# A fused AdaLN block: GpSimd's order of work, fewer dummy matmuls, and a wait at the end of TensorE's branch

## The chip, the cores and the metric

The kernel runs on one core of a Trainium2 chip. The metric is the device time of one execution in microseconds (us); a number for a kernel is the median of its runs. The engines are called as in the profile: PE (TensorE, with PEld for its weight loads), DVE (VectorE), ACT (ScalarE), POOL (GpSimd) and SP (SyncE, which here issues the DMAs). A "q" behind an engine's name (PEldq, SPq) marks what its sequencer does: branches, waits, DMA issues.

## The reference

The block takes x of 2 batches x 512 tokens x 256 channels and six modulation rows of 256 (shift, scale and gate for two halves), made from c by a small product:

```python
mod = (_silu(c) @ wmod).reshape(2, 6, 1, -1)
sa, ca, ga, sb, cb, gb = (mod[:, i] for i in range(6))
ga, gb = (sign(g) * maximum(abs(g), 0.25) for g in (ga, gb))
h = _layernorm(x) * (1 + ca) + sa
x = x + ga * linear_attention(h, Wq, Wk, Wv, Wo)
h = _layernorm(x) * (1 + cb) + sb
x = x + gb * ffn(h)
```

The attention has 16 heads of 16 channels. It applies phi(y) = elu(y) + 1 to q and k, sums k times v over the tokens of a batch (a 16 x 16 state for each head), multiplies q by that state, divides by q times the sum of k, and applies Wo. The feed-forward part has 704 hidden channels and integer weights: W = (wq - 128) * scale for gate, up and down, and down(silu(gate) * up).

## The kernel before

Everything is resident in SBUF. Tokens lie in tiles of 128: four tiles of a batch, eight in all. Every large product is made in three parts out of rounded operands: high x high, low x high and high x low, so each weight and each activation has a rounded copy ("hi") and a remainder ("lo"). ACT mostly makes the hi copies from PSUM, DVE and POOL the lo parts. Weights come from HBM untransposed and PE transposes them (128 x 128 blocks times an identity), as it does with the normalised x (`xn`) and the attention's output.

Each engine has one program, written out by hand in its order, and semaphores between engines; a wait in an engine's program holds back everything behind it on that engine. PSUM's eight banks go round in a fixed order (`psum_order`), and PE waits (`wait_free`) until a bank's former content has been read.

In order of time, on PE: dummy products of a matrix of ones (`warm_up`, in four groups, `WARM_UP = 5, 6, 1, 2` dummies; a dummy is two matmul instructions), between them the transposes of c and the first half of the modulation; the transposes of Wk and Wv (`kv_weight`); the transposes of batch 0's xn (`h_transposed(0, 0)`, line 930); those of Wq; then k and v of batch 0 (`kv_project_together`, lines 953, 957, 961), q, batch 1's h, k and v, the states (`kv_state`), q of batch 1, the attention of both batches (`attention`, `attn_transposed`, line 990), Wo's transposes (`woT`) and products, the transposes of the nine pieces of the feed-forward weights (`ffn_transposed`), and the feed-forward part.

The feed-forward part stands in a branch. If some integer weight is too wide for a rounded copy, the body with `low_weights` runs, else the shorter one:

```python
wide = pe.value_load(wide_count[0:1, 0:1])
...
with pe.If(wide < 1):
    ffn(False)
with pe.Else():
    ffn(True)
```

With the inputs here `ffn(False)` runs, so at its end PE jumps over the longer body. Behind it stands only the end of the kernel, where all engines wait for each other (line 107 of a helper in the profile).

On DVE, `phi` (line 702) makes k and q out of what ACT has left in two small rings (`exp_ring`, `inc_ring`); each adds 1 to `phi_ready`, in this order: four tiles of k and two halves of q of batch 0, then four tiles of k and two halves of q of batch 1. `clamp_gates` makes the gates between q's halves of batch 0. `output` (lines 803 and 806) scales the down product and adds x; SP stores each tile when its sum is there (`y_ready`), and then waits for all stores. Of batch 1 all four last sums are DVE's (`y_ready[1]`).

On POOL, `weight_hi(j)` (line 414) converts piece j of nine integer pieces to float (`ffn_nat_ready`); PE's `ffn_transposed(j)` and ACT's `sum_squares` (line 521, three pieces for each third of the weights) wait for them. After these come four products of Wo by a gate (line 442, `wo_gated`), for which PE's `woT` waits. `rstd_of` and `h_low` are the other things that POOL does.

On ACT, the opening runs: the modulation's copy (`mod_rows_out`), the hi copy of Wk's transposes (`hi_of`), one tile of xn (`normalise`, line 500; DVE makes the other three, line 631), the hi copy of Wv's, then h (`h_out`, line 508).

Of the kernel before, what the change touches and what calls it, by code (L numbers as in the profile page):

```python
# [20 lines left out]
B, T, C = 2, 512, 256  # L21
# [4 lines left out]
NT = T // P  # L26
NTILE = B * NT
KC = C // P
# [13 lines left out]
EXACT = 2.0 ** 12  # L42
NUM = P + HPC
FFN_FILL = range(0, 2), range(2, 6), range(6, NPIECE)
WARM_UP = 5, 6, 1, 2
H_LOW_AT = 2
H1_AT = 2
BANKS = 8
# [53 lines left out]
def adaln_block(nc, x, Wq, Wk, Wv, Wo, wq_gate, s_gate, wq_up, s_up, wq_down, s_down, c, wmod, out):  # L102
    F32, F32R, I32 = mybir.dt.float32, mybir.dt.float32r, mybir.dt.int32
    ACT, ALU, AX = mybir.ActivationFunctionType, mybir.AluOpType, mybir.AxisListType

    ctx = ExitStack()
    with ctx:
        def sb(name, shape, dt=F32):
            return ctx.enter_context(nc.sbuf_tensor(name, shape, dt))

        def sem(name):
            return ctx.enter_context(nc.semaphore(name))
# [9 lines left out]
        w_nat = sb("w_nat", [P, 4, KC, C])  # L122
# [10 lines left out]
        gates = sb("gates", [P, 2 * KC, B])  # L133
# [19 lines left out]
        wo_gated = sb("wo_gated", [P, B, KC, C])  # L153
# [27 lines left out]
        def wkv_part(buf, w):  # L181

            return buf[:, :, w * C:(w + 1) * C]

        def nat_blocks(buf, j):

            which, i = divmod(j, FW // PIECE)
            whole = buf[:, which * FW:(which + 1) * FW]
            if which < 2:
                return whole[:, i * PIECE:(i + 1) * PIECE].rearrange("p (a n) -> p a n", a=2)  # L190
            return whole.rearrange("p (d h) -> p d h", d=KC)[:, :, i * 2 * P:(i + 1) * 2 * P]
# [26 lines left out]
        def ps(*name):  # L218
            return bank[place[name][0]]

        def wait_filled(eng, *name):
            i, nth = place[name]
            eng.wait_ge(filled[i], nth)

        def fills(ins, *name):
            ins.then_inc(filled[place[name][0]], 1)
# [3 lines left out]
        w_in = [sem(f"w_in_{n}") for n in "qkvo"]  # L230
# [19 lines left out]
        gates_ready = sem("gates_ready")  # L250
# [15 lines left out]
        phi_ready = sem("phi_ready")  # L266
        v_ready = sem("v_ready")
        wo_gated_ready = sem("wo_gated_ready")
# [23 lines left out]
        y_ready = [sem("y_ready_pool"), sem("y_ready_vector")]  # L292
# [21 lines left out]
        def xn_tiles(norm, b):  # L314

            return 3 if (norm, b) == (0, 0) else NT // 2
# [71 lines left out]
        @block.gpsimd  # L388
        def _(pool):
            pool.memset(ident[:], 0.0).then_inc(const_step, 1)  # L390
            pool.memset(head_mask[:], 1.0).then_inc(const_step, 1)
            pool.memset(neg_half[:], -0.5).then_inc(const_ready, 1)
            pool.wait_ge(const_step, 2)
            pool.affine_select(out=ident[:], in_=ident[:], compare_op=ALU.not_equal, fill=1.0, base=0,
                               pattern=[[-1, P]], channel_multiplier=1).then_inc(const_step, 1)

            pool.affine_select(out=head_mask[:], in_=head_mask[:], compare_op=ALU.is_ge, fill=0.0, base=0,
                               pattern=[[-HEAD, HPC]], channel_multiplier=1).then_inc(const_step, 1)
            pool.wait_ge(const_step, 4)
            pool.tensor_scalar(ident_r[:], ident[:], 1.0, 0.0, ALU.mult, ALU.add).then_inc(const_ready, 1)  # L400
            pool.affine_select(out=head_mask[:], in_=head_mask[:], compare_op=ALU.is_ge, fill=0.0, base=HEAD - 1,
                               pattern=[[HEAD, HPC]], channel_multiplier=-1).then_inc(const_ready, 1)
            pool.wait_ge(const_ready, 3)
            pool.memset(v_tok[:, :, :, P:P + 1], 1.0).then_inc(const_ready, 1)
            def rstd_of(norm, b):
                pool.wait_ge(var_eps_ready, norm * B + b + 1)
                pool.tensor_tensor(rstd[:, b * NT:(b + 1) * NT], var_eps[:, b * NT:(b + 1) * NT], neg_half[:],  # L407
                                   ALU.pow).then_inc(rstd_ready, 1)

            def weight_hi(j):  # L410
                pool.wait_ge(ffn_in[j // (FW // PIECE)], (16, 16, 2 * 16)[j // (FW // PIECE)])
                if j == FW // PIECE - 1:
                    pool.wait_ge(ffn_tail_in, 2 * 16)
                pool.tensor_scalar(nat_blocks(ffn_nat, j), nat_blocks(w_int, j), -float(ZERO_POINT), 1.0,  # L414
                                   ALU.add, ALU.mult).then_inc(ffn_nat_ready, 1)

            def h_low(norm, b):

                i = norm * B + b
                pool.wait_ge(h_full_ready[0], i + 1)  # L420
                pool.wait_ge(h_hi_ready[0], i + 1)
                pool.tensor_tensor(act_lo[:, 0, b * T:(b + 1) * T], h_full[:, 0, :],  # L422
                                   act_hi[:, 0, b * T:(b + 1) * T].bitcast(F32), ALU.subtract).then_inc(h_lo_ready[0], 1)

            def add_residual(b, t):
                n = b * NT + t
                pool.wait_ge(y_scaled, n + 1)
                pool.tensor_tensor(y[:, n, :], y[:, n, :], x_tok[:, n, :], ALU.add).then_inc(y_ready[0], 1)  # L428

            rstd_of(0, 0)  # L430
            h_low(0, 0)
            rstd_of(0, 1)
            pool.wait_ge(pads_ready, 1)
            for j in range(NPIECE):
                weight_hi(j)
                if j == H_LOW_AT:
                    h_low(0, 1)
            pool.wait_ge(gates_ready, 1)
            pool.wait_ge(w_in[3], 16)
            for b in range(B):  # L440
                for k in range(KC):
                    pool.tensor_scalar(wo_gated[:, b, k, :], w_nat[:, 3, k, :], gates[:, k, b:b + 1], 1.0,
                                       ALU.mult, ALU.mult).then_inc(wo_gated_ready, 1)
            rstd_of(1, 0)
            h_low(1, 0)
            rstd_of(1, 1)
            for b in range(B):
                for m in range(MC):
                    if (b, m) == (0, H1_AT):
                        h_low(1, 1)  # L450
                    if b == 1 and m >= MC - NT:
                        add_residual(0, m - (MC - NT))
# [3 lines left out]
        def _(act):  # L456
# [4 lines left out]
            def mod_rows_out(part):  # L461

                act.wait_ge(mod_rows_filled, part + 1)
                act.activation(mod_rows[:, part, :], ps("mod", part)[:, 0:P], ACT.Copy).then_inc(mod_rows_copied, 1)

            def hi_of(ready, to, *use):

                wait_filled(act, *use)
                src = ps(*use)[:, :]
                if len(to.shape) == 3:  # L470
                    src = src.rearrange("p (a n) -> p a n", a=to.shape[1])
                return act.activation(to, src, ACT.Copy).then_inc(ready, 1)
# [23 lines left out]
            def normalise(norm, b):  # L496

                act.wait_ge(neg_mean_ready, norm * B + b + 1)
                for n in range(b * NT + xn_tiles(norm, b), (b + 1) * NT):
                    act.activation(xn[:, n, :], x_tok[:, n, :], ACT.Identity, bias=neg_mean[:, n:n + 1],  # L500
                                   scale=rstd[:, n:n + 1]).then_inc(xn_ready[1], 1)
# [40 lines left out]
                hi_of(ffn_hi_ready, ffn_T(ffn_hi, j), "ffnT", j)  # L542

            mod_rows_out(0)
            hi_of(w_hi_ready, wkv_part(wkv_hi, 0), "wkvT", 0)
            normalise(0, 0)
            hi_of(w_hi_ready, wkv_part(wkv_hi, 1), "wkvT", 1)
            h_out(0, 0)
            hi_of(w_hi_ready, wq_hi, "wqT", 0)
# [336 lines left out]
        def _(pe):  # L886
# [25 lines left out]
            def modulation_turned(part):  # L912

                pe.wait_ge(mod_rows_copied, part + 1)
                fills(pe.transpose(ps("mod", part)[:, P:2 * P], mod_rows[:, part, :], ident[:]), "mod", part)
# [140 lines left out]
            def ffn(with_low):  # L1056
# [24 lines left out]
                for t, m in early + [(t, m) for t in range(NT) for m in range(MC) if (t, m) not in early]:  # L1081
# [5 lines left out]
                    if m == MC - 1:  # L1087
                        fills(last, "down", 1, t)

            def warm_up(products):  # L1090
                for _ in range(products):
                    last = pe.matmul(ps("warm", 0)[:, 0:P], ones[:], ones[:], start=True, stop=True)  # L1092
                return last
# [5 lines left out]

            pe.wait_ge(ones_ready, 1)  # L1100
            warm_up(WARM_UP[0])
            pe.wait_ge(const_ready, 4)
            pe.wait_ge(cs_rows_ready, 1)
            pe.transpose(ps("mod", 0)[:, P:P + B * KC], cs_rows[:], ident[0:B * KC, 0:B * KC]).then_inc(cs_turned, 1)
            warm_up(WARM_UP[1])
            pe.wait_ge(cs_ready, 1)
            pe.wait_ge(wm_in[0], 16)
            modulation(0, range(SA, GA))
            kv_weight(0)
            modulation_turned(0)  # L1110
            warm_up(WARM_UP[2])
            kv_weight(1)
            fills(warm_up(WARM_UP[3]), "warm", 0)
            h_transposed(0, 0)
            pe.wait_ge(w_in[0], 16)
            fills(transposed(("wqT", 0), [w_nat[:, 0, o, k * P:(k + 1) * P] for k in range(KC) for o in range(KC)]), "wqT", 0)
# [93 lines left out]
```

## Time and profile before

| | us |
|---|---|
| median of 3 runs | 89.12 (88.90 to 89.19) |
| the profiled execution | 88.33 |
| its span, first to last recorded instruction | 86.52 |
| PE busy | 81.1 (94%) |
| DVE busy | 65.4 (76%) |
| ACT busy | 54.6 (63%) |
| POOL busy | 23.8 (27%) |

Times of single instructions come from the one profiled execution, counted from its span's start. The difference of 1.81 us between its time and its span lies around the recorded instructions. A matmul's end is modelled, so a row of pipelined matmuls is read by the distance between their starts. The granted clock of TensorE stands at its full value in all 40 slices of the page.

### The profile page before, as it was taken

Reading aid. Unit: us, or ns where it says so; the run is one execution under the profiler, and the core shown is the slowest. Engines: PE = TensorE matmul, PEld = TensorE weight load, DVE = VectorE, ACT = ScalarE, POOL = GpSimd, SP = SyncE. Lnnn points to the kernel's source line nnn. Section 1 sums busy time; section 2 is a strip of 40 time slices with the busy share of each in tenths; the row PEclk is TensorE's granted clock in tenths of the full one; section 3 lists DMA queues with packets and bytes.
Section 4 is the critical chain, followed back from the end, with each engine's and each line's share of the span. In section 5 each row is a group of like instructions: output and inputs, shape, how many; then the busy total and the mean of one; then the engine's idle time right before and its main releaser. Section 6 shows DMA issues by size and latency. Waiting matters only on the chain. (4 is left out here: it accounts for less than half of the span.)

```text
span 86.5 us, 1583 instructions
## 1 busy us (share of the span) xinstructions
PE 81.1 (94%) x550; PEld 71.4 (82%) x550; DVE 65.4 (76%) x162; ACT 54.6 (63%) x109; POOL 23.8 (27%) x37
## 2 busy tenths in 40 slices
PE   4999799999999999999998999999999999999950
PEld 4898687877889899899998798888888988999940
DVE  2085599889797559699999697669988898648770
ACT  3306780997675889959497994697878670452000
POOL 5003050936999400000013062200700004130300
PEclk9999999999999999999999999999999999999999
DMA  1999999990000000000000000000000001101243
GB/s 16 344 347 389 400 371 311 337 217 7 0 0 4 0 4 0 8 0 0 0 0 0 8 0 0 0 0 0 0 4 0 8 0 56 65 19 41 68 144 107
DMA packets 6849, 7.08 MB, mean 82 GB/s; under 512 B 2356, under 2 KB 5816, under 8 KB 6840
## 3 DMA queue, kind: packets, MB, share of 16 engines
q1 hardware_dynamic: 6832, 6.96, 24.8%
q8 instruction: 6, 0.10, 0.5%
q14 instruction: 3, 0.02, 0.1%
q10 hardware_dynamic: 8, 0.00, 0.0%
HBM read 5.91 MB, written 1.05 MB: 80 GB/s over the span
## 5 line engine op out<-in xcount | busy, mean ns | idle before, releaser
L1044 PE MATMUL bank<-act_hi,ffn_hi 128*128 128x512 f32 x44 | 13.5, 395 | 0.0
L1044 PE MATMUL bank<-act_lo,ffn_hi 128*128 128x512 f32 x44 | 13.4, 393 | 0.0
L784 DVE SCALAR_TENSOR_TENSOR inc_ring<-bank,suT,exp_ring 128x512 f32<-128x512 f32 (+1 forms) x12 | 9.0, 750 | 4.4 <-ACT exp_ring L532 2.0
L532 ACT ACTIVATE exp_ring<-bank,sgT 128x512 f32<-128x512 f32 (+1 forms) x12 | 8.0, 678 | 5.4 <-PE bank L1044 5.4
L407 POOL TENSOR_TENSOR rstd<-var_eps,neg_half 128x4 f32<-128x4 f32 x4 | 4.1, 1016 | 24.6 <-DVE var_eps L621 24.6
L422 POOL TENSOR_TENSOR act_lo<-h_full,act_hi 128x512 fp32r<-128x512 f32 x4 | 6.0, 1491 | 16.2 <-ACT h_full L512 16.2
L1044 PEld LDWEIGHTS bank<-act_lo,ffn_hi 128*128 128x128 f32 x44 | 8.3, 188 | 1.8
L539 ACT ACTIVATE work<-inc_ring 128x512 fp32r<-128x512 f32 (+1 forms) x12 | 7.5, 627 | 3.2 <-DVE inc_ring L784 3.2
L482 ACT ACTIVATE exp_ring<-bank 128x256 f32<-128x256 f32 (+1 forms) x12 | 5.6, 463 | 5.7 <-PE bank L961 2.3
L1044 PEld LDWEIGHTS bank<-act_hi,ffn_hi 128*128 128x128 f32 x44 | 7.9, 189 | 1.4
L890 PE MATMUL bank<-work,act_hi 128*128 128x256 f32 (+1 forms) x40 | 7.9, 306 | 0.2 <-issue 0.2
L428 POOL TENSOR_TENSOR qT<-qT,x_tok 128x256 f32<-128x256 f32 x4 | 3.0, 738 | 15.1 <-DVE qT L803 15.1
L794 DVE TENSOR_TENSOR work<-inc_ring,work 128x512 fp32r<-128x512 f32 x10 | 7.1, 708 | 0.0
L1092 PE MATMUL bank<-ones 128*128 128x128 f32 x28 | 6.0, 382 | 1.1 <-DVE ones L599 1.1
L890 PEld LDWEIGHTS bank<-work,act_hi 128*128 128x128 f32 x40 | 5.9, 188 | 0.8 <-issue 0.4
L702 DVE SCALAR_TENSOR_TENSOR k_tok<-exp_ring,inc_ring 128x256 f32<-128x256 f32 x8 | 5.3, 666 | 1.6 <-ACT inc_ring L483 1.6
L414 POOL TENSOR_SCALAR work<-w_int 128x512 fp32r<-128x512 int32 x9 | 6.4, 734 | 0.2 <-DMA w_int<-in_L_ffn_wq_up 0.2
L1092 PEld LDWEIGHTS bank<-ones 128*128 128x128 f32 x28 | 5.4, 287 | 1.1 <-DVE ones L599 1.1
L1074 PEld LDWEIGHTS bank<-ffn_hi,work 128*128 128x128 f32 x44 | 5.8, 191 | 0.3
L612 DVE BATCH_NORM_STATS2 stats<-x_tok 128x6 f32<-128x256 f32 x16 | 5.8, 416 | 0.4 <-DMA x_tok<-in_L_attn_x 0.2
L1074 PE MATMUL bank<-ffn_hi,work 128*128 128x256 f32 x44 | 5.9, 283 | 0.0
L1085 PE MATMUL bank<-ffn_hi,work 128*128 128x256 f32 x44 | 5.6, 285 | 0.0
(100 smaller groups left out, 175.0 us busy)
## 6 DMA issues: line engine op xcount, KB each, us to landing
x_tok<-in_L_attn_x SPq DMA_DIRECT2D x2, 512.0 KB, 4.9
wm<-in_L_wmod SPq DMA_DIRECT2D x1, 1024.0 KB, 8.3
out<-qT SPq DMA_DIRECT2D x8, 128.0 KB, 1.9
w_int<-in_L_ffn_wq_down SPq DMA_DIRECT2D x1, 704.0 KB, 9.1
w_int<-in_L_ffn_wq_gate SPq DMA_DIRECT2D x1, 640.0 KB, 10.1
w_int<-in_L_ffn_wq_up SPq DMA_DIRECT2D x1, 640.0 KB, 9.3
wm<-in_L_wmod SPq DMA_DIRECT2D x1, 512.0 KB, 4.4
w_nat<-in_L_attn_Wk SPq DMA_DIRECT2D x1, 256.0 KB, 4.7
```

Source lines behind the costliest of these rows:

```text
L414: pool.tensor_scalar(nat_blocks(ffn_nat, j), nat_blocks(w_int, j), -float(ZERO_POINT), 1.0, ALU.add, ALU.mult).then_inc(ffn_nat_ready, 1)
L422: pool.tensor_tensor(act_lo[:, 0, b * T:(b + 1) * T], h_full[:, 0, :], act_hi[:, 0, b * T:(b + 1) * T].bitcast(F32), ALU.subtract).then_in ...
L482: act.activation(exp_ring[:, i % RING, 0:width], src, ACT.Exp).then_inc(exp_ready, 1)
L532: last = act.activation(silu_ring[r, i % RING, :], ps("gate", b, m)[r, :], ACT.Silu, scale=sgT[r, m:m + 1])
L539: act.activation(gu_hi[b][r, m, :], gu_ring[r, (b * MC + m) % RING, :], ACT.Copy).then_inc(gu_hi_ready, 1)
L612: dve.bn_stats(stats[:, n, :], x_tok[:, n, :]).then_inc(bn_done, 1)
L784: last = dve.scalar_tensor_tensor(gu_ring[r, i % RING, :], up, suT[r, m:m + 1], silu_ring[r, i % RING, :], ALU.mult, ALU.mult)
L794: dve.tensor_tensor(gu_lo[b][:, m, :], gu_ring[:, i % RING, :], gu_hi[b][:, m, :].bitcast(F32), ALU.subtract).then_inc(gu_lo_ready, 1)
L890: last = pe.matmul(dst, lhsT, rhs, start=i == 0, stop=i == len(pairs) - 1)
L1044: last = pe.matmul(ps(name, b, m)[:, :], up_weight(weight, names.index(name), k, m), act[:, k, tok], start=step is steps[0], stop=step is ...
L1074: last = pe.matmul(ps("down", 0, t)[:, 0:C], lhsT, rhs, start=(i, j) == (0, 0), stop=i == MC - 1 and j == with_low)
L1092: last = pe.matmul(ps("warm", 0)[:, 0:P], ones[:], ones[:], start=True, stop=True)
```

## The change

Four things are changed.

- POOL makes the four gated Wo products behind the third conversion and batch 0's and 1's `h_low`; then it waits until `phi_ready` is 10, which is batch 1's last phi of k, and makes the other six conversions.
- The dummies become 5, 5, 1: one fewer in the second group, and the two that stood between Wv's transposes and those of xn are gone. The single dummy now closes the group's bank and stands ahead of Wv's transposes as before.
- ACT's tile of xn comes ahead of the hi copy of Wk's transposes.
- At the end of `ffn`, inside the branch, PE waits for DVE's four last sums.

```diff
-WARM_UP = 5, 6, 1, 2
+WARM_UP = 5, 5, 1
...
+            def gate_weights():
+
+                pool.wait_ge(gates_ready, 1)
+                pool.wait_ge(w_in[3], 16)
+                for b in range(B):
+                    for k in range(KC):
+                        pool.tensor_scalar(wo_gated[:, b, k, :], w_nat[:, 3, k, :], gates[:, k, b:b + 1], 1.0,
+                                           ALU.mult, ALU.mult).then_inc(wo_gated_ready, 1)
+
...
             for j in range(NPIECE):
+                if j == 3:
+                    gate_weights()
+
+                    pool.wait_ge(phi_ready, 2 * NT + KC)
                 weight_hi(j)
                 if j == H_LOW_AT:
                     h_low(0, 1)
-            pool.wait_ge(gates_ready, 1)
-            pool.wait_ge(w_in[3], 16)
-            for b in range(B):
-                for k in range(KC):
-                    pool.tensor_scalar(wo_gated[:, b, k, :], w_nat[:, 3, k, :], gates[:, k, b:b + 1], 1.0,
-                                       ALU.mult, ALU.mult).then_inc(wo_gated_ready, 1)
...
             mod_rows_out(0)
+            normalise(0, 0)
             hi_of(w_hi_ready, wkv_part(wkv_hi, 0), "wkvT", 0)
-            normalise(0, 0)
             hi_of(w_hi_ready, wkv_part(wkv_hi, 1), "wkvT", 1)
...
                     if m == MC - 1:
                         fills(last, "down", 1, t)
 
+                pe.wait_ge(y_ready[1], NT)
+
...
             kv_weight(0)
             modulation_turned(0)
-            warm_up(WARM_UP[2])
+            fills(warm_up(WARM_UP[2]), "warm", 0)
             kv_weight(1)
-            fills(warm_up(WARM_UP[3]), "warm", 0)
             h_transposed(0, 0)
```

## Rows read from the trace of the kernel before

**Rows 1.** The page: span, and PE's busy time, share and instructions
```profile
span 86.5 us, 1583 instructions
...
PE 81.1 (94%) x550; PEld 71.4 (82%) x550; DVE 65.4 (76%) x162; ACT 54.6 (63%) x109; POOL 23.8 (27%) x37
```

**Rows 2.** Busy time by stretch: its length, busy us of each engine (instructions), clock, DMA
```profile
10.60:46.50 35.90, 35.89 (x267) 31.48 (x267) 30.90 (x82) 27.61 (x65) 14.34 (x17) 1.00 0.27 79
...
83.40:86.50 3.10, 0.00 (x0) 0.00 (x0) 0.80 (x2) 0.00 (x0) 0.00 (x0) 1.00 0.33 107
```

**Rows 3.** The chain of waits, its end: start, length, what
```profile
83.81 0.43 DVE qT L806
```

**Rows 4.** Timeline of the opening: start, length, instruction, count [idle before, what ended it]
```profile
2.20 0.47 SPq L347 DMA_DIRECT2D w_nat<-in_L_attn_Wv  x1
...
7.43 1.05 DVE L631 TENSOR_SCALAR xn<-x_tok,mean_var,rstd 128x256 f32<-128x256 f32 x3
...
7.95 0.59 ACT L500 ACTIVATE xn<-x_tok,neg_mean,rstd 128x256 f32<-128x256 f32 x1
8.06 0.61 PE L1092 MATMUL bank<-ones 128*128 128x128 f32 x4
...
8.44 0.59 ACT L472 ACTIVATE work<-bank 128x512 fp32r<-128x512 f32 x1
...
8.50 1.04 PE L930 MATMUL bank<-ident,xn 128*128 128x128 f32 x8
...
9.54 0.78 ACT L508 ACTIVATE act_hi<-bank,modT 128x512 fp32r<-128x512 f32 x1 [0.50 <-PE bank L930]
9.65 0.81 DVE L644 TENSOR_SCALAR act_hi<-bank,modT 128x512 fp32r<-128x512 f32 x1 [1.03 <-PE bank L930]
...
10.61 2.11 PE L953 MATMUL bank<-work,act_hi 128*128 128x512 f32 x8 [0.63 <-DVE act_hi L644]
```

**Rows 5.** DMA issues: count, size, us from issue to landing
```profile
w_nat<-in_L_attn_Wv SPq DMA_DIRECT2D x1, 256.0 KB, 5.3
```

**Rows 6.** POOL's two lines: count, shortest/median/longest ns, first and last start
```profile
L414 POOL TENSOR_SCALAR work<-w_int x9: 609/756/1048, 16.0 to 25.6; 128x512 fp32r<-128x512 int32 x9
...
L442 POOL TENSOR_SCALAR wo_gated<-w_nat,gates x4: 472/676/1155, 26.2 to 28.4; 128x256 f32<-128x256 f32 x4
```

**Rows 7.** Timeline, 24 to 36 us
```profile
24.53 0.15 DVE L682 TENSOR_SCALAR gate_sign<-bank 128x8 f32<-128x8 f32 x1
...
25.67 1.12 DVE L702 SCALAR_TENSOR_TENSOR qT<-exp_ring,inc_ring 128x512 f32<-128x512 f32 x1
...
29.30 0.42 DVE L702 SCALAR_TENSOR_TENSOR k_tok<-exp_ring,inc_ring 128x256 f32<-128x256 f32 x1 [0.41 <-ACT inc_ring L483]
...
31.00 0.69 DVE L702 SCALAR_TENSOR_TENSOR qT<-exp_ring,inc_ring 128x512 f32<-128x512 f32 x1 [0.85 <-ACT inc_ring L483]
...
32.11 0.17 DVE L719 TENSOR_SCALAR den<-bank 128x16 f32<-128x16 f32 x1 [0.29 <-PE bank L890]
...
33.38 0.68 DVE L702 SCALAR_TENSOR_TENSOR qT<-exp_ring,inc_ring 128x512 f32<-128x512 f32 x1
...
34.15 0.84 ACT L521 ACTIVATE squares<-work 128x768 bf16<-128x768 f32 x1
...
34.62 1.28 PE L990 MATMUL bank<-ident,xn 128*128 128x128 f32 x8
```

**Rows 8.** Instructions of line 1184 and of the kernel's end: count, durations in ns, starts
```profile
L1184 PEldq COMPARE_BRANCH  x2: 92/1917/3742, 49.2 to 81.0; - x2
...
L107 PEldq DRAIN  x1: 68/68/68, 84.8 to 84.8; - x1
...
L107 SPq DRAIN  x1: 7/7/7, 86.3 to 86.3; - x1
```

**Rows 9.** DMA in 82.1 to 82.2 (queue: packets, MB, share), stores issued in 82 to 83
```profile
q8 instruction: 1, 0.02, 71.2%
...
out<-qT SPq DMA_DIRECT2D x1, 128.0 KB, 2.6
```

## The prediction, made ahead of the run

> **What bounds the kernel now.** I began with the page's busy times: TensorE (PE) is busy for 94% of the span, far ahead of the other engines [rows 1]. A mean over stages does not say where a change counts, so next came the busy time by stretch: from 10.6 to 46.5 us PE is busy for 35.89 of 35.90 us, and after 83.4 us it does nothing more [rows 2]. Within the middle stretch the waits show one named stop, at its very start. So three things set the time: when the middle stretch starts, whether anything makes a hole in it, and what follows the last matmul. The chain of waits ends with the vector engine's last sum, which starts at 83.81 and takes 0.43 us [rows 3], so it ends at 84.24; the span ends at 86.52, 2.28 us later, and that stretch is the last store's landing and the closing barrier. The three edits each touch one of these places, and I take them in that order.
>
> **The start: fewer dummies, and ScalarE's normalise ahead of a weight copy.** Ahead of the eight transposes of the normalised x stand four dummy instructions (two dummies, each two instructions) at 8.06; the transposes start at 8.50, end at 9.54, and the copies of h on ScalarE and VectorE start at 9.54 and 9.65; the first big product waits for the second of these until 10.61 [rows 4]. Eight in 1.04 us with an instruction of about 0.27 us leaves a step of (1.04 - 0.27) / 7 = 0.11 us, so four dummies are 0.44 us. They do not all come back, because the transposes then wait for their data. VectorE makes three tiles of xn from 7.43 to 8.48 [rows 4]; the fifth transpose needs the third tile. Before, it started at 8.50 + 4 x 0.11 = 8.94. A PE that stands waiting starts 0.15 us behind VectorE's end (10.46 to 10.61, [rows 4]), so after the change the fifth starts at 8.48 + 0.15 = 8.63: 0.31 us earlier. The fourth tile is ScalarE's, at 7.95 to 8.54 before; with the step of 0.49 us between ScalarE's instructions (7.95, 8.44, [rows 4]) the moved normalise starts 0.49 us earlier, ends near 8.1 and is no limit. The two weight copies then start near 8.06 and 8.55, so ScalarE is free for h at 9.04, ahead of the transposes' new end.
>
> The dummy taken from the second group buys nothing more: the second weight's transposes cannot start ahead of Wv, issued at 2.20 [rows 4] and landing 5.3 us later [rows 5], at 7.5. The removed 0.22 us therefore becomes a wait there, and so does the new place of the single dummy. PE ran its transposes at the same step behind and ahead of the larger hole from 9.98 to 10.61, so I cost such a hole at nothing; if it slowed PE's clock, the eight transposes would take twice their 1.04 us and the gain would be gone. The start's bounds are 0.2 and 0.4 us; I take **-0.31 us**. As the middle stretch has no hole, all of it should reach the end.
>
> **The middle: Pool's order.** Before, Pool converted nine pieces (0.61 to 1.05 us each) between 16 and 26 us and then made four gated weights (0.47 to 1.16 us each) [rows 6]. Now it stops after three, waits for the gates, makes the gated weights, waits for the last phi of k, and converts the other six, at 3.7 to 4.7 us for six of 0.61 to 0.78. While Pool converts, VectorE's phi of a 512-wide q takes 1.12 us (at 25.67), against 0.69 and 0.68 when Pool stands still (31.00, 33.38) [rows 7]; its gate step from PSUM at 24.53 takes 0.15 us beside a conversion, so what reads PSUM is not drawn out. What is freed between 22 and 26 us buys nothing: PE had no hole there. It only brings the last phi of k forward, from 29.72 [rows 7] to 29 or so (two phis get about 0.4 us back each).
>
> The six conversions then lie from about 29.0 or 29.7 to 32.7 or 34.4 beside work they did not meet before. Queued behind Pool's two waits are the gated weights and these conversions. The third ends by 32.1, ahead of ScalarE's third sum of squares at 34.15 [rows 7], the first to need it; PE's own use of the moved pieces comes later still. The price is on VectorE. The phi at 31.00 can grow by 0.43 us, of which 0.29 is covered, because the denominator behind it waits that long for PE [rows 7]; that leaves 0.14. The phi at 33.38 can grow by the same 0.43 if the sixth conversion is still running, and here nothing covers it: PE's transposes of the attention at 34.62 already take 1.28 us for eight instead of 1.04 [rows 7], waiting for VectorE. So the middle costs between 0 and 0.57 us. As the conversions should be over near 33, ahead of the second phi, I take **+0.10 us**. The Trainium skill ("SBUF — State Buffer", section "Who interferes with whom") says that a VectorE instruction with two inputs in SBUF is shut out for the whole of a GpSimd instruction that reads SBUF; the 1.12 us bears this out, and by the rule alone the reciprocal between the two phis, with one input, would not be held, so the middle would come to 0 rather than 0.10.
>
> **The end: PE's new wait.** PE's program has two branch instructions on the line of its `If`. The one at 49.2 takes 0.092 us; the one at 81.0 takes 3.742 us [rows 8]. The second is the jump over the other body. PE's sequencer reaches it while matmuls are still queued, and they run to 83.3, so until now it lay beside PE's own work and the store. In that time an instruction fetch moves: one packet from 82.1 or just after, 71.2% of 16 engines over 0.1 us, so 1.14 us long [rows 9]. From the jump's end at 84.75, PE's drain starts 0.07 us later and takes 0.07 [rows 8]; it then waits for the others.
>
> After the change the sequencer stands at the new wait from about 81 until the last sum, and only then jumps. Behind the wait on PE stand the jump, the drain and the closing barrier, for which every engine waits. From the last sum: 0.05 for the semaphore, 3.74 for the jump, 0.14 to the end of the drain, and 0.2 for the barrier (the span's 86.5 less SP's drain at 86.3, [rows 8]): 4.13 us, against the 2.28 that the store and barrier take now. That adds 4.13 - 2.28 = **+1.85 us**. What could be won is bounded too: the store that overlapped the fetch took 2.6 us to land [rows 9], but it was not the last one, so its relief gives nothing. The jump's cost after the change is bounded below by the first branch's 0.09 us, which is nothing on the path (up to 2.28 - 0.39 = 1.89 us hides behind the store), and above by about 4.2 us if its fetch meets the last store. I take the row of the same instruction, 3.74.
>
> **Sum.** -0.31 + 0.10 + 1.85 = +1.64 us. The profiled execution took 88.33 us with a span of 86.52; 88.33 + 1.64 = 89.97. The median of the runs shown is 89.12, 0.79 above the profiled one, so the median after is 89.12 + 1.64 = **90.8 us**.
>
> **The rivals.**
> **A, the jump is cheap or hidden.** If it takes under 1.89 us behind the wait, the store's landing still ends the span and only start and middle count: -0.31 + 0.10 = -0.21, 88.9 us, the faster side. For it: the first branch took 0.09 us, and part of the 3.74 may be waiting for matmuls that will then be done. Against it: the first branch was just as much ahead of queued work and did not wait, and the fetch alone starts 1.1 us behind the jump and lasts 1.14. It decides below 2.1 us. The Trainium skill ("Advanced Engine Details and Errata", section "Control Flow Timing") gives about 108 ns for a compare-and-branch, which would be this case; the first branch agrees, the second is 35 times that. The Trainium skill ("Runtime: NRT & Kernel Launch", section "Instruction fetch mechanics") says that a taken branch out of the loaded window waits for a fetch, which would be the forecast.
> **B, the jump costs its fetch but less than 3.74.** With 1.1 us to the packet, 1.14 for it and little behind, or a faster fetch beside quiet queues, 2.3 to 3.2 us: +0.2 to +1.1 in all, 89.3 to 90.2 us.
> **C, the conversions hit both phis.** If the last phi of k does not come earlier, the middle costs 0.57 us: -0.31 + 0.57 + 1.85 = +2.11, 91.2 us. For it, the sixth conversion would end at 34.4; against it, the freed 22 to 26 us.
>
> **How the numbers follow.** Forecast 0.66, with its own range from 90.0 (start -0.4, middle 0, jump 3.2) to 91.4 (start -0.2, middle 0.3, jump 3.9); A 0.18; B 0.11; C 0.05. The range reaches down to A's own time, 88.9, which leaves out about half of A and some tails: 88.9 to 91.4. A measurement of this kernel can tell about 0.3%, or 0.27 us, from no change (its three runs lie 0.29 us apart). A at -0.21 is split, 0.08 faster and 0.10 the same; of B 0.01 is the same; the rest is slower, 0.81.
>
> **What would show it.** In the profile after, the first big product should start near 10.3; from there to 46 PE should have no new hole, or one of at most half a microsecond near 35; the six conversions should start near 29 and q's phis between 22 and 26 should be short; the last sum should end near 84.0; the second branch should start right behind it and take 3.7 us, PE's drain being the last of all engines', near 87.9. A branch well under 2 us would make the forecast wrong, and so would a branch that starts where it does now; a hole near 35 of more than 0.6 us would make the middle wrong.

## The result, and the profile after

The changed kernel takes 89.82 us (median of 10 runs, 89.24 to 90.39) against 89.25 us (10 runs, 87.74 to 90.48) for the kernel before in the same runs. Executions of the kernel before scatter by about 3%, and the ratios here take of each kernel only the runs within 1.5% of its fastest, so they are not the ratios of these medians, which lie 0.57 us apart: the ratio is 1.0153, with a 95% interval from 1.0083 to 1.0223. That is about 0.7 to 2.0 us slower; the forecast was +1.64 us, 90.8 us, with a range from 88.9 to 91.4. The profiled execution took 89.68 us with a span of 87.86, 1.34 us above that of before [rows 1].

By stretch, the profiles differ as follows: the first big product starts at 10.33 instead of 10.61 (-0.28 us); from there to the transposes of the second norm's xn it is 36.41 us against 36.40 (0.01); from these to the last sum 37.03 against 37.22 (-0.19); from the last sum to the end of the span 4.09 against 2.29 (+1.80).

The page after, with PE's busy time as in [rows 1]:

```profile
span 87.9 us, 1572 instructions
...
PE 80.7 (92%) x544; PEld 70.7 (80%) x544; DVE 63.7 (72%) x162; ACT 54.5 (62%) x109; POOL 23.2 (26%) x37
```

Busy time by stretch, which answers to [rows 2]: the middle is as full as it was, and PE's idle end has grown from 3.1 to 5.0 us.

```profile
10.30:46.20 35.90, 35.87 (x267) 31.48 (x267) 29.14 (x82) 27.54 (x65) 13.75 (x17) 1.00 0.28 81
...
82.90:87.90 5.00, 0.00 (x0) 0.00 (x0) 0.83 (x2) 0.00 (x0) 0.00 (x0) 1.00 0.21 67
```

The opening's timeline, which answers to [rows 4]:

```profile
7.41 1.05 DVE L638 TENSOR_SCALAR xn<-x_tok,mean_var,rstd 128x256 f32<-128x256 f32 x3
7.53 0.60 ACT L507 ACTIVATE xn<-x_tok,neg_mean,rstd 128x256 f32<-128x256 f32 x1 [0.38 <-DVE neg_mean L635]
7.73 0.42 PEld L907 LDWEIGHTS bank<-ident,w_nat 128*128 128x128 f32 x4 [0.16 <-DMA w_nat<-in_L_attn_Wv]
...
8.22 1.04 PE L937 MATMUL bank<-ident,xn 128*128 128x128 f32 x8
...
9.37 0.81 DVE L651 TENSOR_SCALAR act_hi<-bank,modT 128x512 fp32r<-128x512 f32 x1 [0.77 <-PE bank L937]
...
10.33 2.10 PE L960 MATMUL bank<-work,act_hi 128*128 128x512 f32 x8 [0.63 <-DVE act_hi L651]
```

The transposes of xn start at 8.22 and run at the full step. PE now stands idle for Wv, which landed 5.5 us behind its issue here, 0.2 later than before [rows 5].

The timeline from 24 to 36 us, which answers to [rows 7]:

```profile
24.60 2.77 POOL L423 TENSOR_SCALAR wo_gated<-w_nat,gates 128x256 f32<-128x256 f32 x4 [2.91 <-DVE gates L694]
25.01 0.69 DVE L709 SCALAR_TENSOR_TENSOR qT<-exp_ring,inc_ring 128x512 f32<-128x512 f32 x1 [0.32 <-ACT inc_ring L490]
...
28.22 0.42 DVE L709 SCALAR_TENSOR_TENSOR k_tok<-exp_ring,inc_ring 128x256 f32<-128x256 f32 x1 [0.41 <-ACT inc_ring L490]
28.73 3.97 POOL L414 TENSOR_SCALAR work<-w_int 128x512 fp32r<-128x512 int32 x6 [1.36 <-DVE k_tok L709]
30.71 0.93 DVE L709 SCALAR_TENSOR_TENSOR qT<-exp_ring,inc_ring 128x512 f32<-128x512 f32 x1 [1.65 <-ACT inc_ring L490]
...
33.09 0.68 DVE L709 SCALAR_TENSOR_TENSOR qT<-exp_ring,inc_ring 128x512 f32<-128x512 f32 x1
...
34.34 1.27 PE L997 MATMUL bank<-ident,xn 128*128 128x128 f32 x8
```

The six conversions lie from 28.73 to 32.70. The first of the two q phis beside them takes 0.93 us, the second runs clear of them at 0.68, and PE's transposes at 34.34 take 1.27 us, as they did.

The branch, the drains and the end, which answer to [rows 8]; then the same stretch's instruction packet over 84.7 to 84.9 and the last store's landing, which answer to [rows 9]:

```profile
L1192 PEldq COMPARE_BRANCH  x2: 92/1897/3702, 48.9 to 83.8; - x2
...
L107 SPq DRAIN  x1: 7/7/7, 87.5 to 87.5; - x1
L107 PEldq DRAIN  x1: 68/68/68, 87.6 to 87.6; - x1
```

```profile
q8 instruction: 1, 0.02, 40.7%
...
out<-qT SPq DMA_DIRECT2D x1, 128.0 KB, 3.5
```

The chain's last sum (`83.34` + 0.43) ends at 83.77. The branch starts 0.04 us behind it and takes 3.70 us; PE's drain is the last of all engines'. But SP is only 0.1 us ahead of it. An instruction packet starts at about 84.78 and lasts 1.3 us, and the last store takes 3.5 us to land. Most of its packets had ended by 85.14; the last nine came one by one from 86.08, where the instruction packet ended, to 86.80. In the kernel before, the last store, issued at 84.26, took 1.9 us:

```profile
out<-qT SPq DMA_DIRECT2D x1, 128.0 KB, 1.9
```

### The profile page after: what moved, and what is told of

Same layout as the page of the kernel before. It is cut to its first block and busy times, and to the rows that moved or that the text cites. A ratio compares the mean times of both kernels' runs of the same rounds, so it can differ in the third digit from the quotient of the medians.

```text
span 87.9 us, 1572 instructions
## 1 busy us (share of the span) xinstructions
PE 80.7 (92%) x544; PEld 70.7 (80%) x544; DVE 63.7 (72%) x162; ACT 54.5 (62%) x109; POOL 23.2 (26%) x37
## 3 DMA queue, kind: packets, MB, share of 16 engines
HBM read 5.91 MB, written 1.05 MB: 79 GB/s over the span
## 5 line engine op out<-in xcount | busy, mean ns | idle before, releaser
L1101 PE MATMUL bank<-ones 128*128 128x128 f32 x22 | 5.4, 422 | 1.1 <-DVE ones L606 1.1
L1101 PEld LDWEIGHTS bank<-ones 128*128 128x128 f32 x22 | 4.8, 318 | 1.1 <-DVE ones L606 1.1
L709 DVE SCALAR_TENSOR_TENSOR k_tok<-exp_ring,inc_ring 128x256 f32<-128x256 f32 x8 | 4.4, 562 | 1.6 <-ACT inc_ring L490 1.6
```

## The experiments

In what follows a kernel is the changed one with the edit shown, unless the text says that it is the one before.

**Without the wait (e1).**

```diff
-                pe.wait_ge(y_ready[1], NT)
```

> The changed kernel without PE's new wait. Theory J (the jump over the other body is what costs, because behind the wait nothing hides it): the jump goes back to about 81 us, beside queued matmuls, the span ends 2.28 us behind the last sum as before, and only the start is left: 0.3 to 0.5 us faster than before, span 86.0 to 86.3, ratio 0.994 to 0.997. Rival N (the loss comes from Pool's order or the dummies): still 1 to 1.5 us slower than before, span near 87.8.

Measured: ratio to the kernel before 0.9932 (0.9848 to 1.0016), span 86.4. The branch lies beside the matmuls again, at 80.9, and the span ends 2.30 us behind the last sum:

```profile
L1190 PEldq COMPARE_BRANCH  x2: 92/1947/3802, 49.1 to 80.9; - x2
...
L107 SPq DRAIN  x1: 7/7/7, 86.2 to 86.2; - x1
```

The loss goes with the wait, as theory J says. The expected gain of 0.3 to 0.5 us is not clear of the interval, and in this profile the start was hardly earlier: the first big product began at 10.58, because PE's slow steps of the opening lasted longer. Its modulation products took 1.08 us here against 0.64 in the kernel before:

```profile
6.16 1.08 PE L915 MATMUL bank<-wm,cs_wide 128*32 128x128 f32 x16
```

**The wait alone (e2, on the kernel before).**

```diff
+                pe.wait_ge(y_ready[1], NT)
```

> The kernel before with PE's wait as the only change. Theory J: the second branch starts within 0.05 us of the last sum, takes 3.7 us, and the span ends 4.1 us behind the last sum instead of 2.28: +1.8 us, span 88.3, ratio 1.020. Rival N: the wait is hidden behind the last store, span 86.5, ratio 1.000.

Measured: ratio 1.0196 (1.0147 to 1.0245). The branch starts 0.04 us behind the last sum, takes 3.90 us, and the tail is 4.29 us; the span of 89.0 is 0.7 above the expected one because this execution's start was 0.3 late, its feed-forward part 0.2 and its branch 0.2 longer. The wait costs the whole loss without any other part of the change.

```profile
L1186 PEldq COMPARE_BRANCH  x2: 92/1997/3902, 49.7 to 84.8; - x2
```

**The start alone (e3, on the kernel before).** The edit is the diff's lines on `WARM_UP`, on `warm_up` and on ScalarE's `normalise(0, 0)`.

```diff
-WARM_UP = 5, 6, 1, 2
+WARM_UP = 5, 5, 1
```

> The kernel before with the fewer dummies and ScalarE's normalise ahead of the weight copy, nothing else. Theory J: the first big product starts at 10.33 instead of 10.61 and all of it reaches the end: -0.28 us, span 86.2, ratio 0.997. Rival: PE's middle stretch gives it back, span 86.5, ratio 1.000.

Measured: in the profile the first big product starts at 10.36, the way to the second norm's transposes is 36.39 us as before, and the span is 86.2. No ratio could be formed from its runs. So the profile shows -0.25 us at the start and no stretch that gives it back; the runs of e3 do not settle it.

**Pool's order alone (e4).** The edit is the wait taken out as above, and the start's lines set back:

```diff
-                pe.wait_ge(y_ready[1], NT)
...
-WARM_UP = 5, 5, 1
+WARM_UP = 5, 6, 1, 2
```

> The kernel before with Pool's new order alone. Theory J: the phis between 22 and 26 us shrink to 0.42 and 0.69, the conversions lie at 28.9 to 33, the phi of q near 31 grows by 0.2 to 0.4 and that is covered: 0 us, span 86.5, ratio 1.000. Rival (the order is where the changed kernel won 0.19 us between 47 and 83 us): -0.2 us, span 86.3, ratio 0.998.

Measured: ratio 0.996 (0.9884 to 1.0037), no difference that these runs can tell. In its profile the opening was 0.75 us late and the last store landed late, so only its middle is read here: 36.39 us from the first big product to the second norm's transposes, against 36.40, and the phi and conversions behave as in the changed kernel (0.96 us, and 3.98 us for six):

```profile
29.77 3.98 POOL L414 TENSOR_SCALAR work<-w_int 128x512 fp32r<-128x512 int32 x6 [1.35 <-DVE k_tok L709]
31.73 0.96 DVE L709 SCALAR_TENSOR_TENSOR qT<-exp_ring,inc_ring 128x512 f32<-128x512 f32 x1 [1.63 <-ACT inc_ring L490]
```

**The wait kept, nothing to jump over (e5), and little to jump over (e9).** Both leave PE's part of the computation for wide weights out, which these inputs do not enter.

```diff
             with pe.Else():
-                ffn(True)
+                warm_up(1)
```

That is e9; e5 has no `Else` at all.

> The changed kernel, its wait kept, but without PE's other body (the one for wide weights, which these inputs never enter), so PE has nothing to jump over. Theory J (the jump's instruction fetch costs): no second branch and no fetch behind the wait, the span ends 2.3 us behind the last sum, span 86.0, 0.3 to 0.5 us faster than before. Rival W (the wait itself, or PE arriving last at the closing barrier, costs): as the changed kernel, span 87.9.

> The same with an other body of one dummy product, so that a jump is left but a short one. Theory J: the second branch starts behind the last sum and takes under 0.3 us, no instruction packet follows it, span 86.0 as without the body. Rival W (any taken jump costs 3.7 us): span 87.9.

Measured: e5 0.9928 (0.9873 to 0.9983), e9 0.9913 (0.9863 to 0.9962), both faster than the kernel before by these intervals. The second branch starts behind the last sum as in the changed kernel and takes 0.178 us, no instruction packet comes behind it, and the tail is 2.28 us in both. e5, then e9:

```profile
L1192 PEldq COMPARE_BRANCH  x2: 87/132/178, 48.9 to 83.8; - x2
...
L107 SPq DRAIN  x1: 7/7/7, 85.8 to 85.8; - x1
```

```profile
L1192 PEldq COMPARE_BRANCH  x2: 87/132/178, 49.2 to 84.4; - x2
```

e9's span was 86.6 and not 86.0, by a later start (10.62) and a longer feed-forward part (37.32 us). So the wait by itself costs nothing that shows, nor does PE's late arrival: the jump over the long body does.

**The wait set earlier: third sum (e6), second sum (e7), second scaled tile (e10).**

```diff
-                pe.wait_ge(y_ready[1], NT)
+                pe.wait_ge(y_ready[1], NT - 1)
```

For e7 it is `NT - 2`, for e10 `pe.wait_ge(y_scaled, NT + 2)`.

> The changed kernel with PE waiting for the third of the last four sums instead of the fourth. Theory J: the branch starts 1.17 us earlier, near 82.6, takes 3.7 us, PE's drain ends near 86.5 and the span near 86.7: about 1.1 us faster than the changed kernel, 0.2 slower than before. If the fetch also holds up the last store on one DMA engine, the store's landing ends the span, somewhere from 86.7 to 87.5.

> The changed kernel with PE waiting for the second of the last four sums. Theory J: the branch runs from about 81.85 to 85.6 and is hidden behind the last store, as a jump that ends within 1.9 us of the last sum is: span 86.0 to 86.2, 0.3 to 0.5 us faster than before. Rival (the first or second fetch of the jump holds up the last store on one DMA engine): a last landing 1 us or more behind the other engines' landings, span near 87.

> The changed kernel with PE waiting until the second of the last four tiles is scaled (before its x is added), the whole computation kept. Theory J: the jump starts near 81.4 and ends near 85.2, its first fetch packet runs from about 82.5 to 83.7 and holds only earlier stores, its second comes at about 86.1, behind the last store's landing: span 86.0 to 86.2, 88.0 us, with little spread. Rival (a packet of the jump still meets the last store): a last landing 0.5 us or more late, span 86.7 or more, 88.5 to 89.

Measured: e6 1.0063 (1.0006 to 1.0121), span 87.4; e7 1.0006 (0.9943 to 1.007), span 87.1; e10 0.9958 (0.9907 to 1.0008), span 87.1. e6's branch takes 4.16 us, its last store 3.1 us to land; its tail is 3.51 us. In e7 the branch and PE's drain end at 86.4 but SP's drain comes at 86.9; the last store's issue, the longest of the eight (shortest, median and longest), took 1.01 us instead of 0.33:

```profile
L1192 PEldq COMPARE_BRANCH  x2: 92/2057/4022, 49.1 to 82.3; - x2
L107 PEldq DRAIN  x1: 68/68/68, 86.4 to 86.4; - x1
...
L107 SPq DRAIN  x1: 7/7/7, 86.9 to 86.9; - x1
...
L384 SPq DMA_DIRECT2D out<-qT x8: 332/332/1012, 72.3 to 84.2; - x8
```

So in e7 it is the last store and not PE that ends the span, with a tail of 2.95 us. That is the span of the rival in that expectation, but not quite its mechanism: the jump's packet, from 83.45 to 84.87, held up the store's issue, and no part of the store landed far behind the rest. The jump ended 2.1 us behind the last sum, 0.2 more than the 1.9 up to which it was expected to be hidden. In e10 it ended 1.4 us behind. There the packet runs from 83.0 to 84.4 and meets the issue of the store before the last, which takes 1.46 us:

```profile
L384 SPq DMA_DIRECT2D out<-qT x8: 332/344/1456, 72.4 to 84.8; - x8
```

The last store's issue had to wait for that, and the tail is 2.72 us: theory J's "holds only earlier stores" was too simple. e10 computes everything. Its 12 runs lie between 87.78 and 88.98 us (median 88.14), those of the kernel before beside it between 88.13 and 91.44 (23 runs, median 90.35); by the ratio its gain is not clear.

**The kernel before with a short other body (e12).** It leaves the same part out as e9.

> The kernel before with its other body (for wide weights, not entered here) cut to one dummy product, nothing else. Theory J (the scatter of the kernel before, 87.7 to 91.1 us, is the jump's second packet meeting the last store): span 86.5, runs within 0.6 us of each other near 88.3. Rival (the scatter comes from the start or the chip): the runs scatter over 2 us or more as before.

```diff
             with pe.Else():
-                ffn(True)
+                warm_up(1)
```

Measured: ratio 0.9972 (0.9916 to 1.0027), span 86.8, the runs between 88.15 and 89.20 us (12 runs) beside 88.13 to 91.44 for the kernel before. The branch is short (0.178 us at 81.3). The spread goes with the long body, as theory J says, though the runs lie 1.05 us apart and not 0.6. That the jump's second packet is what spreads them is not shown by this run.

**The wait set later (e8) and the bodies swapped (e13), one execution each.**

```diff
-                pe.wait_ge(y_ready[1], NT)
+                pe.wait_ge(out_stored, 16 * NTILE)
```

> The changed kernel with PE waiting until all stores have landed. Theory J: no fetch meets the last store, which lands 1.9 us behind its issue as before, at about 85.65; the jump starts there, 3.7 us, and the span ends 0.35 behind it: 89.7 to 89.9, 1.9 us above the changed kernel. Rival (the jump is long only beside DMA traffic): a branch under 3 us, span below 89.

Measured: span 89.9. The last store lands 1.9 us behind its issue, the branch starts 1.9 us behind the last sum and takes 3.32 us, in the quiet behind the last store. So the jump is long without the stores' traffic too, and the rival's bound of 3 us does not hold.

```profile
L1192 PEldq COMPARE_BRANCH  x2: 92/1707/3322, 49.4 to 86.3; - x2
```

```diff
-            with pe.If(wide < 1):
-                ffn(False)
-            with pe.Else():
-                ffn(True)
+            with pe.If(wide > 0):
+                ffn(True)
+            with pe.Else():
+                ffn(False)
```

That is e13; it has no wait either.

> The changed kernel without the wait and with the two bodies swapped, so that PE jumps over the long body ahead of the feed-forward part and not behind it. Theory J: the first branch, near 49, takes 3.7 us, of which about 2 us lie beside queued matmuls; PE's first feed-forward matmul comes 1.7 us late, the span ends 2.3 us behind the last sum, 87.7 to 88.0. Rival (the jump is short when matmuls are queued behind it): span 86.0.

Measured: span 90.1. The branch takes 4.12 us from 48.9 on; PE runs out of queued matmuls at 51.1 and starts again at 53.20 after 2.11 us idle, where 1.7 were expected. From one start to the next it is 2.39 us, against 0.11 in the changed kernel, so the jump costs 2.3 us there. The tail is 2.28 us. Another 1.6 us come behind the hole: PE falls to the lower of its two clocks, 1.2 GHz, from 54.43 to 57.84. The stretches' fields are as in [rows 2], PE's matmuls in brackets and its granted clock behind Pool's:

```profile
L1190 PEldq COMPARE_BRANCH  x1: 4124/4124/4124, 48.9 to 48.9; - x1
```

```profile
51.20:53.20 2.00, 0.00 (x0) 0.03 (x1) 1.93 (x9) 0.79 (x1) 0.00 (x0) 1.00 0.00 0
53.20:54.40 1.20, 1.20 (x5) 1.02 (x6) 0.04 (x1) 0.00 (x0) 1.01 (x1) 1.00 0.05 14
54.40:58.40 4.00, 4.00 (x12) 3.14 (x11) 1.56 (x4) 2.41 (x5) 0.00 (x0) 0.57 0.00 0
58.40:62.40 4.00, 4.00 (x23) 3.37 (x22) 2.95 (x5) 2.69 (x5) 0.00 (x0) 1.00 0.01 4
```

From 54.43 to 57.84 eight steps from one 512-wide product to the next take 0.41 to 0.43 us each; just ahead of that and behind it a step is 0.23 us. (The counts of the last two rows are not to be compared: the 23 hold eight short transposes.)

## Why the prediction came out as it did

**The end (+1.85 forecast, +1.80 measured).** The size is right, and by the mechanism named: the second branch behind the last sum took 3.70 us, 3.74 before. e1 and e2 show that the wait carries the whole loss, e5 and e9 that without the long body it carries none. The Trainium skill ("Runtime: NRT & Kernel Launch", section "Instruction fetch mechanics") says that a taken branch out of the loaded window waits for a fetch; the 3.3 to 4.2 us over the long body against 0.178 us over the short one agree with it. The packets' times in the traces agree too: in all eleven profiles with a jump over the long body, the branch ends 1.36 to 1.44 us behind the end of its packet, whose start (0.95 to 1.80 us behind the branch's) and length (0.92 to 1.74 us) vary. Rival A falls: behind the wait the jump was neither cheap nor hidden. The Trainium skill ("Advanced Engine Details and Errata", section "Control Flow Timing") gives about 108 ns for a compare-and-branch; the branches with nothing far to reach lie around that (87 to 178 ns here), and this one does not. Rival B falls with it: it assumed little behind the packet, where 1.43 us follow here, and even in e8's one execution, with the stores landed, the branch took 3.32 us.

One step was too small. I costed what the fetch does to the stores as a relief worth nothing, and gave the jump an upper bound "if its fetch meets the last store". I did not take the reverse, the fetch holding up the store: here the last store landed 1.6 us late, and SP came only 0.1 us ahead of PE. The sum was right because PE's own end covers it. In e10 the jump ended 1.4 us behind the last sum, and the tail was still 0.4 us longer than before. So it is not so that a jump of up to 1.89 us behind the last sum "hides behind the store", as the prediction put it, when its packet meets a store or its issue.

**The start (-0.31 forecast, -0.28 measured).** The size came out, by another limit. The step that missed is that VectorE's third tile would hold the fifth transpose to 8.63: it ran at 8.22 + 4 x 0.11 = 8.66, on PE's own pace behind Wv's transposes. The two dummies gave back their whole 0.44 us (the transposes of xn start 0.5 us behind Wv's landing instead of 1.0), and Wv landed 0.2 us later in this execution. That the two made nearly the forecast's size is luck. Weights landing and PE's first step at full pace move the start between executions by as much as the edit does: the first big product began at 10.20 to 10.82 us in the ten profiles with it (10.50 on the mean) and at 10.61 to 11.36 in the four without (10.98). What the edit does itself is steadier: from the start of Wv's transposes to that of xn's it is 0.43 to 0.49 us in those ten and 0.88 or 0.89 in the four.

**The middle (+0.10 forecast, +0.01 measured).** Within its bounds and slightly over-sized. The first q phi grew by 0.24 us, all of it covered by the wait for PE; the conversions were over at 32.70, so the second did not grow, and rival C's condition did not come about. All 14 profiles take 36.37 to 36.41 us here, with either order on Pool.

**The median (90.8 us forecast, 89.82 measured).** This step missed by more than any stretch. The prediction's sum gives 89.97 us for a profiled execution, and it was 89.68; to that it added 0.79 us, by which the median of the kernel before lay above its profiled execution. In the changed kernel the median lies 0.14 us above. The 0.79 was of the size of the kernel before's own scatter (its runs here lie 2.7 us apart), which the changed kernel does not share (1.15 us). The upper end of the forecast's own range is also mis-added: its terms (-0.2, +0.3 and a jump of 3.9) give 91.2 and not 91.4.

**What was not forecast** is -0.19 us in the feed-forward part. e2, whose code there is the same as before, took 37.38 us, e1 37.11, e9 37.32, e12 37.12: the stretch scatters by 0.35 us between executions, so nothing in the change is needed for it.

What stays open is why the runs of the kernel before lie up to 3 us apart. Those of e1, e3 and e4, which also jump over the long body while matmuls run, lie 2.5 to 3.0 us apart; those of e5, e7, e9, e10 and e12 lie 0.5 to 1.2 us apart. That points at the jump's second packet and the last store. In the profile of the kernel before, this packet starts at 85.58, just as the store's packets end (85.60). In that of e4, an execution of 90.42 us, the two meet: the packet lies from 85.90 to 87.14, and the last packets of the store end at 87.76 where the others had ended by 86.26. Whether this makes up all of the spread is not shown.

## What to carry to other kernels

A branch's closing jump over a long unused body cost 3.3 to 4.2 us of PE's sequencer here, so ask what queued work lies beside it: a wait set ahead of it turns a hidden cost into the end of the kernel. Shorten the body that is jumped over, where that can be, before moving the jump: e9 and e5, which leave the part for wide weights out, were the fastest kernels here, at 0.9913 and 0.9928 of the time before. And the jump's packet is itself a DMA: look at which store it will meet. A median taken over from a scattering kernel is no part of a forecast for one that does not scatter.

## What the runs showed of the hardware

- A jump over the long body took 3.32 to 4.16 us in every place tried, beside stores, beside matmuls or alone, and ended 1.36 to 1.44 us behind its instruction packet's end in all eleven profiles; over one dummy product it took 0.178 us.
- Where an instruction packet (0.9 to 1.5 us long) met the last store, 128 KB that otherwise took 1.9 us to land took 3.1 to 3.7 us; where one met a store's issue, the issue took up to 1.46 us instead of 0.33.
- Behind 2.11 us of idle PE in e13 the granted clock was 0.57 on the mean of 54.4 to 58.4 us, so mostly at 1.2 GHz, at a price of 1.6 us (eight steps of 0.43 instead of 0.23 us); behind the 0.63 us hole in the opening it stayed at 1.00 in the kernels before and after.
- VectorE and Pool hold each other up from both sides: a phi of q beside a conversion took 0.93 and 0.96 us instead of 0.69, and the conversion beside it 1.05 instead of 0.62.
